# Half 1's last feed forward sum in two banks of 128 columns, with statistics of each column half

## The diff under test

Half 1's last feed forward sum gets two banks, 128 columns in each, declared as one tensor `two_banks` of 2 x 512 columns (the banks called 3 and 4 before). Each of the eight products with 256 columns is written as two with 128, one for each bank, and each bank's last product signals by itself. VectorE takes the statistics of each 128 columns, aggregates the two sets, and applies mean and inverse root to both banks with one instruction. The output is stored by one DMA as before. Half 0's path is the same, written without the index of the half. TensorE also waits for half 1's x3 to have been written, as its attention output was summed in bank 4.

```diff
-        bank = [ctx.enter_context(nc.psum_tensor(f"bank{i}", [P, 512], f32)) for i in range(8)]
+        bank = [ctx.enter_context(nc.psum_tensor(f"bank{i}", [P, 512], f32)) for i in (0, 1, 2, 5, 6, 7)]
+        two_banks = ctx.enter_context(nc.psum_tensor("bank3_and_4", [P, CT, 512], f32))
+        bank[3:3] = [two_banks[:, c, :] for c in range(CT)]
...
-        ff_out = [bank[5], bank[3]]
+        ff_out = bank[5]
+        last_sum = two_banks[:, :, 0:P]
...
                 if j == 0:
-                    if h == 0:
-                        pe.wait_ge(y2_ready[1].sem, y2_ready[1].nth())
-                    else:
-                        pe.wait_ge(kv_ready[1].sem, kv_ready[1].nth())
-                last = pe.matmul(ff_out[h][:, 0:D], ff_hid[h][:, j, :], w[:, W2 + j * D:W2 + (j + 1) * D], start=j == 0, stop=j == FT - 1)
-                if j == FT - 1:
-                    last.then_inc(ff_done[h].sem, 1)
+                    pe.wait_ge(kv_ready[1].sem, kv_ready[1].nth())
+                    pe.wait_ge(x3_ready[1].sem, x3_ready[1].nth())
+                for c in range(CT):
+                    col = W2 + j * D + c * P
+                    last = pe.matmul(last_sum[:, c, :], ff_hid[1][:, j, :], w[:, col:col + P], start=j == 0, stop=j == FT - 1)
+                    if j == FT - 1:
+                        last.then_inc(last_z.sem, 1)
+
+            def last_residual():
+
+                for c in range(CT):
+                    pe.matmul(last_sum[:, c, :], x3_t[1][:, c, :], ident, start=False, stop=False)
...
-                dve.wait_ge(ff_done[1].sem, ff_done[1].nth())
-                then(dve.bn_stats(st[1][:, 3, :], out_from[1]), ln_stats[3][1])
-                dve.bn_aggr(mv[1][:, 3, :], st[1][:, 3, :]).then_inc(ln_mv[3][1].sem, 1)
+            def last_stats_of(c):
+                dve.wait_ge(last_z.sem, last_z.nth(c))
+                dve.bn_stats(st_last[:, c * 6:(c + 1) * 6], last_sum[:, c, :]).then_inc(last_stats.sem, 1)
+
+            def last_inverse():
+                dve.wait_ge(last_stats.sem, last_stats.nth(CT - 1))
+                dve.bn_aggr(mv[1][:, 3, :], st_last[:]).then_inc(ln_mv[3][1].sem, 1)
                 dve.wait_ge(last_root.sem, last_root.nth())
                 dve.reciprocal(rs[1][:, 3, 1:2], rs[1][:, 3, 0:1]).then_inc(ln_rstd[3][1].sem, 1)
...
+            def last_apply():
+                dve.wait_ge(ln_rstd[3][1].sem, ln_rstd[3][1].nth())
+                both = out_tok[1][:].rearrange("p (c n) -> p c n", n=P)
+                dve.tensor_scalar(both, last_sum, mv[1][:, 3, 0:1], rs[1][:, 3, 1:2], ALU.subtract, ALU.mult).then_inc(last_ready.sem, 1)
```

More of the change, by code:

```diff
@@ L141, in program @@
         ff_t, ff_hid = [t[:, 0:FT, :] for t in hid], [t[:, FT:2 * FT, :] for t in hid]
-        st_first = sb("first_ln_stats", [P, CT * 6])
+        st_first, st_last = sb("first_ln_stats", [P, CT * 6]), sb("last_ln_stats", [P, CT * 6])
         st, mv, rs = (halves(n, [P, 4, k]) for n, k in (("ln_stats", 6), ("ln_mean_var", 2), ("ln_rstd", 2)))
-        bank = [ctx.enter_context(nc.psum_tensor(f"bank{i}", [P, 512], f32)) for i in range(8)]
+        bank = [ctx.enter_context(nc.psum_tensor(f"bank{i}", [P, 512], f32)) for i in (0, 1, 2, 5, 6, 7)]
+        two_banks = ctx.enter_context(nc.psum_tensor("bank3_and_4", [P, CT, 512], f32))
+        bank[3:3] = [two_banks[:, c, :] for c in range(CT)]
         ring = bank[0:3]
@@ L211, in program @@
             S2(n) for n in ("qk_ready", "num_ready", "den_z", "den_max", "den_inv", "inv_wide", "inv_turn", "o_ready", "attn_z", "x3_ready", "x3_turn", "x3_copied"))
-        ff_z, ff_tanh, ff_silu, ff_ready, ff_done, out_ready = (
-            S2(n) for n in ("ff_z", "ff_tanh", "ff_silu", "ff_ready", "ff_done", "out_ready"))
+        ff_z, ff_tanh, ff_silu, ff_ready = (S2(n) for n in ("ff_z", "ff_tanh", "ff_silu", "ff_ready"))
+        ff_done, last_z, last_stats, last_ready, out_ready = (S(n) for n in ("ff_done", "last_z", "last_stats", "last_ready", "out_ready"))
         y4_ready = S("y4_ready")
@@ L252, in _ @@
             load(W3, WCOLS, w3_loaded)
-            for h in range(HALVES):
-                sp.wait_ge(out_ready[h].sem, out_ready[h].nth())
-                sp.dma_start(out[at(h), :], out_tok[h][:]).then_inc(out_stored.sem, 16)
+            sp.wait_ge(out_ready.sem, out_ready.nth())
+            sp.dma_start(out[at(0), :], out_tok[0][:]).then_inc(out_stored.sem, 16)
+            sp.wait_ge(last_ready.sem, last_ready.nth())
+            sp.dma_start(out[at(1), :], out_tok[1][:]).then_inc(out_stored.sem, 16)
             sp.wait_ge(out_stored.sem, out_stored.nth(HALVES - 1))
@@ L491, in turn_inverses @@
                 last.then_inc(inv_turn[h].sem, 1)
-            def residual(bk, turned_x, start):
-                for c in range(CT):
-                    pe.matmul(bk[:, c * P:(c + 1) * P], turned_x[:, c, :], ident, start=start and c == 0, stop=False)
             def attention_residual(h):
@@ L503, in attention_residual @@
                     wait_hidden(HALVES * NT - 1, attn_bank[0])
-                residual(attn_bank[h], x2_t[h], True)
+                for c in range(CT):
+                    pe.matmul(attn_bank[h][:, c * P:(c + 1) * P], x2_t[h][:, c, :], ident, start=c == 0, stop=False)
             def attention_out(h):
@@ L528, in ff_second @@
                     pe.wait_ge(had_copied.sem, had_copied.nth(j * D // HAD_PIECE))
-                if j == 0:
-                    if h == 0:
-                        pe.wait_ge(y2_ready[1].sem, y2_ready[1].nth())
-                    else:
-                        pe.wait_ge(kv_ready[1].sem, kv_ready[1].nth())
-                last = pe.matmul(ff_out[h][:, 0:D], ff_hid[h][:, j, :], w[:, W2 + j * D:W2 + (j + 1) * D], start=j == 0, stop=j == FT - 1)
-                if j == FT - 1:
-                    last.then_inc(ff_done[h].sem, 1)
+                if h == 0:
+                    if j == 0:
+                        pe.wait_ge(y2_ready[1].sem, y2_ready[1].nth())
+                    last = pe.matmul(ff_out[:, 0:D], ff_hid[0][:, j, :], w[:, W2 + j * D:W2 + (j + 1) * D], start=j == 0, stop=j == FT - 1)
+                    if j == FT - 1:
+                        last.then_inc(ff_done.sem, 1)
+                    return
+                if j == 0:
+                    pe.wait_ge(kv_ready[1].sem, kv_ready[1].nth())
[3 more added lines that the diff above has]
+                    last = pe.matmul(last_sum[:, c, :], ff_hid[1][:, j, :], w[:, col:col + P], start=j == 0, stop=j == FT - 1)
+                    if j == FT - 1:
+                        last.then_inc(last_z.sem, 1)
+            def last_residual():
+                for c in range(CT):
+                    pe.matmul(last_sum[:, c, :], x3_t[1][:, c, :], ident, start=False, stop=False)
             keep_warm(8)
@@ L706, in _ @@
             ff_second(1, 5)
-            residual(ff_out[1], x3_t[1], False)
+            last_residual()
             ff_second(1, 6)
@@ L1182, in ln2_end @@
                 ln_apply(1, h, x2_tok[h][:], x2_sum[h][:], x2_ready[h])
-            x3_from, out_from = [bk[:, 0:D] for bk in attn_bank], [out_sum[:], ff_out[1][:, 0:D]]
+            x3_from = [bk[:, 0:D] for bk in attn_bank]
             def ln3(h):
@@ L1190, in ln3_end, with ln4, ln4_end @@
                 ln_apply(2, h, x3_tok[h][:], x3_from[h], x3_ready[h])
[L1192 to L1196, removed]
-                dve.wait_ge(ff_done[1].sem, ff_done[1].nth())
-                then(dve.bn_stats(st[1][:, 3, :], out_from[1]), ln_stats[3][1])
-                dve.bn_aggr(mv[1][:, 3, :], st[1][:, 3, :]).then_inc(ln_mv[3][1].sem, 1)
+            def ln4():
+                residual(ff_out, x3_tok[0][:], out_sum[:], ff_done, y4_ready)
+                ln_variance(3, 0, out_sum[:], y4_ready)
+            def ln4_end():
+                ln_apply(3, 0, out_tok[0][:], out_sum[:], out_ready)
+            def last_stats_of(c):
[4 more added lines that the diff above has]
+                dve.bn_aggr(mv[1][:, 3, :], st_last[:]).then_inc(ln_mv[3][1].sem, 1)
                 dve.wait_ge(last_root.sem, last_root.nth())
                 dve.reciprocal(rs[1][:, 3, 1:2], rs[1][:, 3, 0:1]).then_inc(ln_rstd[3][1].sem, 1)
-            def ln4_end(h):
-                ln_apply(3, h, out_tok[h][:], out_from[h], out_ready[h])
+            def last_apply():
+                dve.wait_ge(ln_rstd[3][1].sem, ln_rstd[3][1].nth())
+                both = out_tok[1][:].rearrange("p (c n) -> p c n", n=P)
+                dve.tensor_scalar(both, last_sum, mv[1][:, 3, 0:1], rs[1][:, 3, 1:2], ALU.subtract, ALU.mult).then_inc(last_ready.sem, 1)
             def butterflies(step, minus):
@@ L1359, in _ @@
             ffn(1, 5)
-            ln4(0)
+            ln4()
             ffn(1, 6)
             ffn(1, 7)
-            ln4_end(0)
-            ln4(1)
-            ln4_end(1)
+            ln4_end()
+            last_stats_of(0)
+            last_stats_of(1)
+            last_inverse()
```

(1 more changed line is left out.)

## The program it belongs to

```python
def _layernorm(x, axis=-1, eps=1e-05):
    m = jnp.mean(x, axis=axis, keepdims=True)
    v = jnp.var(x, axis=axis, keepdims=True)
    return (x - m) / jnp.sqrt(v + eps)

def _L1_ffn_ref(x, W1, W2, W3):          # D = 256, H = 1024
    up_gate = jnp.einsum('bsd,hd->bsh', x, W1)
    up_lin = jnp.einsum('bsd,hd->bsh', x, W3)
    hidden = jax.nn.silu(up_gate) * up_lin
    hidden = fwht(hidden)                # Walsh-Hadamard transform over H
    return jnp.einsum('bsh,dh->bsd', hidden, W2)

x = _layernorm(x + _L1_ffn_ref(x, L1_ffn_W1, L1_ffn_W2, L1_ffn_W3), axis=-1)
```

## The kernel as it stood

| | |
|---|---|
| time before, median of 3 (us) | 85.73 (85.68 to 85.76) |
| the profiled execution's time (us) | 86.29 |
| its span on the slowest core, core 7 (us) | 84.5 |
| spans of the other cores (us) | 82.7 to 83.4 |
| granted TensorE clock, mean of each core | 0.993 to 1.000 |
| TensorE busy | 78.2 us, 93% |
| VectorE busy | 58.2 us, 69% |
| ScalarE busy | 42.1 us, 50% |
| chain that ended last, by engine | TensorE 67%, VectorE 17%, issue 6%, DMA 5% |

### One profiled run, no edit

The page is one execution under the profiler, slowest core; times in us unless marked ns, Lnnn a source line. Parts: engine busy times, 40 slices in busy tenths (PEclk is TensorE's granted clock), DMA queues, the critical chain, the costliest instruction groups (busy, mean ns, idle before and its releaser), DMA issues.

```text
span 84.5 us, 1644 instructions; the slowest of 8 cores (82.7 to 84.5 us)
## 1 busy us (share of the span) xinstructions
PE 78.2 (93%) x576; PEld 73.1 (86%) x576; DVE 58.2 (69%) x197; ACT 42.1 (50%) x119; POOL 11.9 (14%) x26
## 2 busy tenths in 40 slices
PE   5979999998999999998999999999999999999910
PEld 5969978996989999896999995999998999999800
DVE  0055086497889998997999893796998525569160
ACT  4284599702968875998980304524131532326110
POOL 6630200072020000031000601200030200002000
PEclk9999999999999999999999999999999999999999
DMA  0989999999999940000000000000000000000101
GB/s 4 238 185 231 306 321 289 338 331 322 326 326 330 322 198 8 8 0 0 0 0 0 8 0 0 4 0 0 0 8 0 0 0 0 0 0 0 62 0 62
DMA packets 2329, 8.92 MB, mean 106 GB/s; under 512 B 393, under 2 KB 658, under 8 KB 1810
## 3 DMA queue, kind: packets, MB, share of 16 engines
q1 hardware_dynamic: 2178, 8.44, 32.5%
q10 hardware_dynamic: 144, 0.39, 1.3%
HBM read 8.57 MB, written 0.26 MB: 105 GB/s over the span
## 4 chain that ended last, share of the span: by engine, by line
PE 67%; DVE 17%; issue 6%; DMA 5%; POOL 1%; ACT 0%; DVEq 0%
PE bank L522 17%; PE bank L534 8%; PE bank L269 6%; PE bank L476 6%; PE bank L320 6%; PE bank L435 5%; DMA gate_a_and_x<-in_head_a 5%; DVE w_sums L1215 3%; DVE mixture L1085 2%; PE bank L291 2%; PE bank L509 2%; PE bank L276 2%; PE bank L496 2%; PE bank L354 2%; PE bank L484 1%
## 5 line engine op out<-in xcount | busy, mean ns | idle before, releaser
L522 PE MATMUL bank<-x_turned,weights_sb 128*128 128x128 f32 x128 | 15.7, 276 | 0.0
L522 PEld LDWEIGHTS bank<-x_turned,weights_sb 128*128 128x128 f32 x128 | 15.2, 192 | 0.4 <-ACT x_turned L717 0.3
L810 ACT ACTIVATE expert_hidden<-bank,vectors_sb 128x128 f32<-128x128 f32 x42 | 13.0, 374 | 2.5 <-PE bank L407 1.8
L407 PE MATMUL bank<-gelu_h,weights_sb 128*128 128x128 f32 x84 | 12.7, 277 | 0.2 <-ACT expert_hidden L810 0.2
L435 PE MATMUL bank<-weights_sb,expert_hidden 128*128 128x128 f32 x80 | 12.3, 277 | 0.0
L407 PEld LDWEIGHTS bank<-gelu_h,weights_sb 128*128 128x128 f32 x84 | 11.1, 191 | 0.7 <-issue 0.4
L435 PEld LDWEIGHTS bank<-weights_sb,expert_hidden 128*128 128x128 f32 x80 | 10.6, 192 | 0.1
L1371 POOL TENSOR_TENSOR ln_rstd<-ln_rstd,neg_half 128x1 f32<-128x1 f32 x7 | 4.3, 620 | 43.7 <-DVE ln_rstd L1013 36.9
L838 ACT ACTIVATE expert_hidden<-bank 128x128 f32<-128x128 f32 x16 | 4.4, 277 | 10.4 <-PE bank L522 10.4
L534 PE MATMUL bank<-weights_sb,expert_hidden 128*128 128x256 f32 x32 | 8.2, 380 | 0.0
L1140 DVE SCALAR_TENSOR_TENSOR expert_hidden<-expert_hidden,bank 128x128 f32<-128x128 f32 x16 | 4.5, 280 | 4.0 <-ACT expert_hidden L838 4.0
(11 more groups left out here) (169 smaller groups left out, 123.6 us busy)
## 6 DMA issues: line engine op xcount, KB each, us to landing
weights_sb<-in_weights SPq DMA_DIRECT2D x4, 1024.0 KB, 21.3
weights_sb<-in_weights SPq DMA_DIRECT2D x2, 768.0 KB, 12.2
weights_sb<-in_weights SPq DMA_DIRECT2D x2, 512.0 KB, 10.3
gate_a_and_x<-in_head_a ACTq DMA_DIRECT2D x1, 384.0 KB, 4.4
gate_x_and_x<-in_head_x SPq DMA_DIRECT2D x1, 384.0 KB, 6.3
weights_sb<-in_weights SPq DMA_DIRECT2D x1, 384.0 KB, 14.6
consts_sb<-in_consts SPq DMA_DIRECT2D x1, 264.0 KB, 6.5
weights_sb<-in_weights SPq DMA_DIRECT2D x1, 264.0 KB, 7.0
```

Of the source, the lines that this page charges most:

```text
L407: pe.matmul(first_bank[n][:, 0:P], w[:, col:col + P], h_gelu[h][:], start=True, stop=True).then_inc(hid_z[h].sem, 1)
L522: last = pe.matmul(in_ring(h, j)[:, g * P:(g + 1) * P], w[:, col:col + P], x3_t[h][:, kt, :], start=kt == 0, stop=kt == CT - 1)
L810: act.activation(hid[h][:, t, :], first_bank[h * NT + t][:, 0:P], ACT.Gelu, bias=b).then_inc(hid_ready[h].sem, 1)
```

## Forecast, written ahead of the run

TensorE was taken to bound the kernel's end, followed by a serial normalization tail. +0.13 us split, -0.12 us statistics and +0.03 us aggregation gave +0.04 us, so 85.77 us, range 85.58 to 85.98 us.

## On the chip

New time over old: 1.0104, so slower.

The changed kernel took 86.52 us (85.79 to 86.75, 4 executions) against 85.73 us for the kernel before (85.68 to 85.76, 3 executions). The ratio is 1.0104, with an interval from 1.0055 to 1.0152. By this comparison the change made the kernel 1% slower. Executions in which the cores of a die ran at a visibly lower clock throughout (95.6 to 96.6 us, on both kernels) are left out of the ratios and counts, and a ratio takes the executions of each kernel that are within 1.5% of its fastest.

What follows compares the result with a forecast made beforehand.

Steps and rivals of the forecast that it cites:

- Both stretches: End of kernel: TensorE's gapless sums and identity products from 76.49 to 80.56 us, then the serial tail from statistics to store.
- The split of eight 256-column products: TensorE's last sums: 16 wide records become pairs of narrow ones, 224 ns against 216 ns each, adding 0.13 us.
- the way to faster that I named: TensorE's last sums: narrow products keep the pace of wide ones, giving 85.64 us; chance of faster by over 0.2%: 0.17.
- The statistics in two parts: Behind the last product: statistics end 0.34 us after it, as in half 0, instead of 0.46 us, gaining 0.12 us.
- The aggregation of 12 numbers: Tail after the statistics: aggregation takes 0.21 us against 0.18, adding 0.03 us.
- The application across two banks: Last normalization: one instruction reads the same 256 columns and again takes 0.54 us.
- The way to slower that I named: Application over two banks costs 0.73 us instead of 0.54, giving 85.96 us; chance of slower by over 0.2%: 0.28.
- The sum of the tail: End of the kernel: +0.13 - 0.12 + 0.03 = +0.04 us, no change that counts; chance of within 0.2%: 0.55.

Runs made afterwards that it cites:

- the second comparison: The changed kernel, unedited, run in more executions beside the kernel before: 85.06 us against 85.07 us, ratio 0.9999 (0.9977 to 1.0022).

## Review

### Why the prediction was right or wrong

**What was forecast.** 85.77 us, no change that counts, from three terms at the end of the kernel: 0.13 us more on TensorE, 0.12 us less for the statistics, 0.03 us more for the aggregation. Measured were 86.52 us, ratio 1.0104 (1.0055 to 1.0152), outside the range of 85.58 to 85.98 us.

**The main cause of the measured 1%** is not in the code that was changed. It is which executions the first comparison happened to hold. In three of its four executions of the changed kernel one core ended 1.4 to 1.8 us after the median of the eight; the three that the kernel before is judged by took 85.68 to 85.76 us, below every execution that is known to hold such a core (86.29 us and more). Run again beside the kernel before, the changed kernel took 85.06 us against 85.07 us, ratio 0.9999 (0.9977 to 1.0022). Late cores appeared there in 4 of 17 executions of the kernel before and in 1 of 11 of the changed one. Over all executions of both kernels it is 9 of 36: 5 of 21 of the kernel before, 4 of 15 of the changed one. That three of four held one by chance is argued: at the share of the second comparison, 5 of 28, it would happen in about 2% of such sets of four (an estimate). Something that made late cores more frequent in the first comparison isn't excluded, and it stays open.

**What makes a core late** is the pace of TensorE at the start. The kernel runs eight products on zeros, which ended at 4.70 us or earlier, and the first gate products start when their weights land, at up to 5.3 us. On the late core of the profiled execution of the kernel before, the eight records of the first gate products then took 2.07 us at 1.2 GHz, where the other seven needed 1.10 to 1.57 us, the second gate's took 1.75 us, where all others needed 1.16 us, and the core was 1.6 us behind one of the others from there to its last normalization. With two products on zeros fewer, and nothing else changed, five of eight cores of the profiled execution started in this way and the kernel took 86.40 us, ratio 1.0149 (1.0118 to 1.0180): a loss of over 1% without the change. For the three long executions of the first comparison themselves there is no trace. That their late cores started slowly is argued from the same size, from the single core and from a granted clock near 1.000, and not shown.

The Trainium skill, "TensorE: Matmul & The Clock Gate", Part 1, says that the moment at which the clock rises isn't tied to the start of the kernel, so that one and the same kernel has different numbers of slow products from run to run. The traces agree: with the same 12 records on zeros, cores of one execution went on at either level after pauses of 0.90 and 0.76 us, the longer pause at the higher level.

**Point by point.**

- "Both stretches are on the path, so what the change adds to one and takes from the other meets in the end", said of TensorE's last sums and of the normalization behind them: right, the two nearly cancel there.
- The split of eight 256-column products: forecast +0.13 us, measured 4.18 - 4.07 = +0.11 us. A pair of narrow records costs 2.68 / 12 = 223 ns against 216 ns for a wide one, so the way to faster that I named, narrow products at the pace of wide ones, didn't happen. The Trainium skill, "TensorE: Matmul & The Clock Gate", Part 1, "Wait — 56ns, not 53.3ns?", gives a fixed cost of about 2.5 ns for each product at the full clock; as an estimate that would be 0.04 us for 16 more records. The trace differs and decides, with 0.11 us.
- The statistics in two parts: forecast -0.12 us, measured -0.13 us, since they end 0.33 us after the last product and not 0.46 us.
- The aggregation of 12 numbers: forecast +0.03 us, measured +0.02 us up to the root.
- The application across two banks: forecast 0.54 us, measured 0.54 us. The way to slower that I named, the 0.73 us of two separate applications, didn't happen.
- The sum of the tail: forecast +0.04 us, measured +0.01 us, 6.21 or 6.22 us against 6.20 or 6.21 us from the last up projection to the application.

**The step that failed** is "Sum: +0.13 - 0.12 + 0.03 = +0.04 us, no change that counts", taken as the difference of the measured times. It set the difference of two medians equal to that of two tails and left out the start of the kernel, in which one core fell 1.4 to 2.2 us behind the median of its eight in about one execution of four, and none did in the others. With three or four executions on each side that alone can move the median by 1%, and a range of 0.2 us either way couldn't hold it. The sign of it stood in the profile: the profiled execution took 86.29 us where the timed ones took 85.73 us, and its slowest core was 1.1 us behind the next.

### What to carry to other kernels

Where the time is that of the slowest of eight cores, look at the spans of all cores in every execution before a difference of 1% is given to a change: one core alone behind the rest, and another one each time, points to a chance delay before it points to the edit. It is no proof, and the same executions have to be looked for in the kernel before. Price a local change by an interval between two points around it in both traces, here 6.21 or 6.22 us against 6.20 or 6.21 us on each of eight cores, which was good to 0.01 us where the medians were off by 1%. Products that only keep TensorE busy while it waits for data have a cost on either side: with 6 the kernel took 86.40 us, with 12 it took 85.66 us, with 8 it took 85.07 us and had a late core in 4 executions of 17. Averaged over all these executions, 8 and 12 are nearly even, 85.46 and 85.60 us, and the 0.6% between them is that of the executions without a late core.

### What the runs showed of the hardware that wasn't expected

- The granted clock of the profile read 1.00 in stretches in which records of 128 columns came every 232 ns instead of 112 ns. The level of 1.2 GHz at the start shows in the pace alone.
- After a pause of 0.90 us TensorE went on at the higher level on one core, and after one of 0.76 us at the lower level on another, in one execution and after the same 12 records at the lower level.
- A delay of 1.61 us at 9.5 us of the span was still 1.57 us at 68.9 us. Nothing between the first gate products and the last feed forward made up for it.
